# Product keys on one core: a reordered pair loop, 16-bit rank matching, and remainders made by POOL

## What was changed

In the loop over pairs:

- TensorE turns the first tile's codes after the first activation step (before: the second) and makes the second tile's similarities one step earlier. The first weight group no longer waits until all GELUs are done; the second one does. The next pair's first similarities stand between the weight groups of the first tile. All four weight groups of the second tile stand among the first outputs, ahead of rows 23, 24, 26 and 28, and the second tile's outputs go to the bank in which the codes are turned.
- ScalarE normalizes the next pair after the 11th GELU, makes the exponentials behind the last GELU, and then rounds the pair's high part.
- POOL makes the two remainders (low parts); VectorE made them before.
- VectorE compares the ranks and multiplies by the keys in fp16 (`match`, with copies `rank_twice` and `best_key_half` of the inputs), and sums the eight numbers by three additions of halves in place of one reduction. Some buffers move between the shared words and buffers of their own. The first residual comes behind all of the second tile's weights.

```diff
@@ -2208,22 +2208,23 @@
         ko = s.sb("ko", [P, R, D])
         kept = s.sem("kept")
         xb, taken = shared.take(taken, (KD, 2 * P))
-        match, taken = shared.take(taken, (2, PICKS, TOP))
+        match = s.sb("match", [P, 2, PICKS, TOP], F16)
+        rank_twice = s.sb("rank_twice", [P, 2, PICKS, 2], F16)
+        best_key_half = s.sb("best_key_half", [P, 2, H, TOP], F16)
         sums, taken = shared.take(taken, (H, TOP, TOP))
         codes, taken = shared.take(taken, (3, 2, PICKS))
         xb_pair = [s.sb(f"xb_pair_{part}", [P, KD, 2 * P], F32R) for part in ("high", "low")]
         hT_pair = [s.sb(f"hT_pair_{part}", [P, KD, 2 * P], F32R) for part in ("high", "low")]
         spare = s.sb("spare", [1, 1])
         ints = s.sb("ints", [P, P], mybir.dt.int32)
-        iota = s.sb("iota", [P, P])
-        best = s.sb("best", [P, 2, H, TOP])
+        best, taken = shared.take(taken, (2, H, TOP))
         best_key = s.sb("best_key", [P, 2, H, TOP], U32)
-        pick = s.sb("pick", [P, H, TOP])
+        pick, taken = shared.take(taken, (H, TOP))
         pick_at = s.sb("pick_at", [P, H, TOP], U32)
         rank = s.sb("rank", [P, 2, PICKS], U32)
         index = s.sb("index", [P, 2, PICKS], U32)
         high = s.sb("high", [P, 2, PICKS], U32)
-        weight = s.sb("weight", [P, H, TOP])
+        weight, taken = shared.take(taken, (H, TOP))
         weight_sum = s.sb("weight_sum", [P, H])
         iota_half = s.sb("iota_half", [P, P], F16)
         code_twice = s.sb("code_twice", [P, 2, HALF, 2], F16)
@@ -2233,7 +2234,7 @@
         sim_bank = [s.ps(f"sim{n}", [P, 512]) for n in range(2)]
         act_bank = [s.ps(f"act{n}", [P, 512]) for n in range(2)]
         g_bank = [s.ps(f"g{n}", [P, 512]) for n in range(2)]
-        out_bank = s.ps("out", [P, 2, D])
+        out_bank = s.ps("out", [P, D])
         turn_bank = s.ps("turn", [P, 512])
 
         iota_made = s.sem("iota_made")
@@ -2258,7 +2259,8 @@
         act_used = [s.counting(f"act_used{q}", R // 4) for q in range(2)]
         out_ready = s.counting("out_ready", 2)
         out_used = [s.counting(f"out_used{t}", 1) for t in range(2)]
-        PICK_LINKS, HOT_LINKS = 11, 3
+        PICK_LINKS, HOT_LINKS = 14, 3
+        TURN_AT, SIMS_AT, SECOND_AT = 0, 3, (23, 24, 26, 28)
         first_links = Chain(s.sem("first_links"))
         links = Chain(s.sem("links"), 2 * (PICK_LINKS + HOT_LINKS))
         block = s.block()
@@ -2275,11 +2277,33 @@
 
         @block.gpsimd
         def _(pool):
+            def xb_remainder(i):
+
+                if exists(i):
+                    pool.wait_ge(xb_high, i + 1)
+                    pool.tensor_tensor(xb_pair[1][:, :, :], xb[:, :, :], xb_pair[0][:, :, :], ALU.subtract).then_inc(xb_low, 1)
+
+            def pair_remainder(i):
+
+                if exists(i):
+                    pool.wait_ge(h_high, i + 1)
+                    pool.tensor_tensor(hT_pair[1][:, :, :], h_pair[:, :, :], hT_pair[0][:, :, :],
+                                       ALU.subtract).then_inc(h_low, 1)
+
             pool.iota(ints[:, :], pattern=[[1, P]], base=0, channel_multiplier=0).then_inc(iota_made, 1)
+            xb_remainder(0)
+            pair_remainder(0)
+            for i in pairs_but_last(pool):
+                xb_remainder(i + 1)
+                pair_remainder(i + 1)
 
         def weight_bank(m, q):
 
             return (g_bank if m % 2 == 0 else act_bank)[q]
+
+        def out_of(t):
+
+            return out_bank[:, :] if t == 0 else turn_bank[:, 0:D]
 
         def batch_norm(act, n):
 
@@ -2292,7 +2316,11 @@
             xb_links.begin(n)
             xb_links.link(act, last)
             act.copy(xb_pair[0][:, :, :], xb[:, :, :]).then_inc(xb_high, 1)
-            act.copy(hT_pair[0][:, :, :], h_pair[:, :, :]).then_inc(h_high, 1)
+
+        def round_pair(act, n):
+
+            if exists(n):
+                act.copy(hT_pair[0][:, :, :], h_pair[:, :, :]).then_inc(h_high, 1)
 
         def rows_of(step):
 
@@ -2320,6 +2348,8 @@
                 n = 2 * i + t
                 pe.wait_ge(codes_ready, n + 1)
                 pe.wait_ge(codes_copied.sem, codes_copied.at(n, 0))
+                if t == 0:
+                    pe.wait_ge(out_used[1].sem, out_used[1].at(i, 0))
                 for m in range(3):
                     last = pe.transpose(turn_bank[:, m * P:(m + 1) * P],
                                         codes[:, m, :, :].rearrange("p a n -> p (a n)"), ident[:, :])
@@ -2346,14 +2376,14 @@
                     n = 2 * i + t
                     pe.wait_ge(hot_ready, n + 1)
                     pe.wait_ge(col_ready.sem, col_ready.at(n, 1))
-                    for q in range(2):
-                        pe.wait_ge(act_used[q].sem, act_used[q].at(i, R // 4))
 
                 def weight_group(t, m):
                     n = 2 * i + t
                     for q in range(2):
                         if m >= 2:
                             pe.wait_ge(g_used[q].sem, g_used[q].at(n, m - 1))
+                        if m == 1 and t == 0:
+                            pe.wait_ge(act_used[q].sem, act_used[q].at(i, R // 4))
                     for j in range(GT):
                         for part in range(2):
                             for q in range(2):
@@ -2371,35 +2401,30 @@
                     pe.wait_ge(out_used[t].sem, out_used[t].at(i, 0))
                     for r in range(R):
                         between(r)
-                        last = pe.matmul(out_bank[:, t, :], gel[:, r, t * P:(t + 1) * P], ko[:, r, :],
+                        last = pe.matmul(out_of(t), gel[:, r, t * P:(t + 1) * P], ko[:, r, :],
                                          start=(r == 0), stop=(r == R - 1))
                     last.then_inc(out_ready.sem, 1)
 
                 def second_weights(r):
-                    if r == 24:
+                    if r == SECOND_AT[0]:
                         start_weights(1)
-                        weight_group(1, 0)
-                    if r == 28:
-                        weight_group(1, 1)
-                    if 24 <= r < 28:
-                        similarities(i + 1, 0, r - 24)
+                    if r in SECOND_AT:
+                        weight_group(1, SECOND_AT.index(r))
 
                 pe.wait_ge(h_low, i + 1)
                 for u in range(16):
                     activations(u)
-                    if u == 1:
+                    if u == TURN_AT:
                         turn_codes(i, 0)
-                    if 4 <= u < 8:
-                        similarities(i, 1, u - 4)
+                    if SIMS_AT <= u < SIMS_AT + 4:
+                        similarities(i, 1, u - SIMS_AT)
                 start_weights(0)
                 for m in range(GU):
                     weight_group(0, m)
+                    similarities(i + 1, 0, m)
                 turn_codes(i, 1)
                 pe.wait_ge(kept, 32)
                 outputs(0, second_weights)
-                weight_group(1, 2)
-                weight_group(1, 3)
-                pe.wait_ge(out_used[0].sem, out_used[0].at(i, 1))
                 outputs(1, lambda r: None)
 
         @block.scalar
@@ -2412,6 +2437,7 @@
                 act.activation(weight[:, :, :], weight[:, :, :], ACT.Exp).then_inc(weight_exp, 1)
 
             batch_norm(act, 0)
+            round_pair(act, 0)
             exponentials(0, 0)
             for i in pairs_but_last(act):
                 act.wait_ge(out_ready.sem, out_ready.at(i, 0))
@@ -2420,10 +2446,11 @@
                     act.wait_ge(act_ready[q], 8 * i + u // 2 + 1)
                     act.activation(gel[:, rows_of(u):rows_of(u) + 2, :].rearrange("p r t -> p (r t)"), act_bank[q][:, :],
                                    ACT.Gelu).then_inc(act_used[q].sem, 1)
-                    if u == 13:
-                        exponentials(i, 1)
-                act.wait_ge(sims_ready, 2 * i + 2)
-                batch_norm(act, i + 1)
+                    if u == 10:
+                        act.wait_ge(sims_ready, 2 * i + 2)
+                        batch_norm(act, i + 1)
+                exponentials(i, 1)
+                round_pair(act, i + 1)
                 exponentials(i + 1, 0)
 
         @block.vector
@@ -2464,17 +2491,25 @@
                 chain.link(dve, dve.tensor_single_scalar(rank[:, 1, :], pick_at[:, :, :].rearrange("p h k -> p (h k)"), 7,
                                                          ALU.bitwise_and))
 
+                dve.tensor_copy(best_key_half[:, :, :, :], best_key[:, :, :, :])
+                chain.link(dve, dve.tensor_copy(rank_twice[:, :, :, :],
+                                                rank[:, :, :].unsqueeze(3).broadcast_to([P, 2, PICKS, 2])))
                 chain.link(dve, dve.tensor_tensor(
-                    match[:, :, :, :].rearrange("p a n k -> p (a n) k"),
-                    rank[:, :, :].rearrange("p a n -> p (a n)").unsqueeze(2).broadcast_to([P, 2 * PICKS, TOP]),
```

(41 more changed lines are left out.)

## The computation

```python
def _L0_ffn_ref(inputs, gamma, beta, w_q, keys, key_in, key_out):
    b, n, d = inputs.shape
    h, nk, _, kd = keys.shape            # 8 heads, 64 keys, 2 halves, 128 wide
    k = 8
    x = inputs.reshape(b * n, d)
    mu = jnp.mean(x, axis=0)
    var = jnp.mean(jnp.square(x - mu), axis=0)
    xn = (x - mu) * jax.lax.rsqrt(var + BN_EPS) * gamma + beta
    q = (xn @ w_q.T).reshape(b, n, 2, h, kd).transpose(2, 0, 1, 3, 4)
    sim = jnp.einsum('pbnhd,hkpd->pbnhk', q, keys)
    s, i = jax.lax.top_k(sim, k)
    sx, sy = (s[0], s[1])
    ix, iy = (i[0], i[1])
    all_scores = (sx[..., :, None] + sy[..., None, :]).reshape(b, n, h, k * k)
    all_idx = (ix[..., :, None] * nk + iy[..., None, :]).reshape(b, n, h, k * k)
    scores, pk = jax.lax.top_k(all_scores, k)
    idx = jnp.take_along_axis(all_idx, pk, axis=-1)
    o = jnp.einsum('bnd,bnhkd->bnhk', inputs, key_in[idx])
    o = jax.nn.gelu(o, approximate=False) * jax.nn.softmax(scores, axis=-1)
    return jnp.einsum('bnhk,bnhkd->bnd', o, key_out[idx])
```

## The kernel as it stood

| | |
|---|---|
| time, median of 3 runs | 2084.04 us (2083.3 to 2089.79) |
| profiled execution | 2087.83 us, span 2085.8 us |
| TensorE (PE) busy | 1865.2 us, 89% |
| VectorE (DVE) busy | 1339.2 us, 64% |
| ScalarE (ACT) busy | 669.6 us, 32% |
| GpSimd (POOL) busy | 155.3 us, 7% |
| mean granted TensorE clock | 0.94 |
| 609 to 1221 us alone | PE 551.2, DVE 460.2, ACT 128.6, POOL 0.0 us; granted clock 0.90 |

### Profiler output for the unedited kernel

How to read it: one execution, slowest core, us unless ns; L and a number is a source line. 1 busy time by engine, 2 the same in 40 slices (tenths; PEclk the granted TensorE clock), 3 DMA queues, 4 the chain that set the end, 5 groups by cost and what they waited for, 6 DMA issues and landing times. The chain is left out here.

```text
span 2085.8 us, 43672 instructions
## 1 busy us (share of the span) xinstructions
PE 1865.2 (89%) x16819; PEld 1564.1 (75%) x16819; DVE 1339.2 (64%) x3551; ACT 669.6 (32%) x1520; POOL 155.3 (7%) x109
## 2 busy tenths in 40 slices
PE   6999998799668898898898967877899999999998
PEld 5877886566567787887787845556688888888887
DVE  4555555377676787787777735665576666666664
ACT  3444344244530220220220214543532332323232
POOL 0000000110000000000000015751000000000000
PEclk9999999799878898898998989998999999999999
DMA  4000000221140000000000030000111101111101
GB/s 153 1 1 0 0 0 1 67 61 41 46 87 3 7 7 2 7 7 3 7 7 2 2 103 13 0 1 27 26 31 16 30 15 30 16 29 19 26 0 41
DMA packets 139318, 48.60 MB, mean 23 GB/s; under 512 B 108178, under 2 KB 138418, under 8 KB 139186
## 3 DMA queue, kind: packets, MB, share of 16 engines
q1 hardware_dynamic: 139186, 46.66, 9.9%
HBM read 42.43 MB, written 4.19 MB: 22 GB/s over the span
## 5 line engine op out<-in xcount | busy, mean ns | idle before, releaser
L2374 PE MATMUL f_out<-f_ko,f_gel 128*128 128x256 f32 x1024 | 264.8, 420 | 19.8 <-DVE f_gel L2545 15.8
L2374 PEld LDWEIGHTS f_out<-f_ko,f_gel 128*128 128x128 f32 x1024 | 215.8, 213 | 59.4 <-DVE f_gel L2545 19.9
L2736 ACT ACTIVATE m_silu<-m_gate 128x512 f32<-128x512 f32 x136 | 81.6, 600 | 379.5 <-PE m_gate L587 379.5
L2817 DVE TENSOR_TENSOR m_act_up<-m_silu,m_up 128x512 f32<-128x512 f32 x136 | 93.5, 687 | 168.9 <-PE m_up L587 124.9
L2801 DVE SCALAR_TENSOR_TENSOR g_x<-m_y,m_combine,g_x 128x256 f32<-128x256 f32 x272 | 118.9, 479 | 51.7 <-PE m_y L587 50.2
L233 ACT ACTIVATE a_prob<-a_score,a_neg_max 128x128 f32<-128x128 f32 x256 | 90.7, 367 | 170.0 <-DVE a_neg_max L223 170.0
L2421 ACT ACTIVATE f_gel<-f_act 128x512 f32<-128x512 f32 x128 | 75.6, 598 | 126.2 <-PE f_act L587 87.4
L587 PE MATMUL f_act<-f_hT_pair_high,f_kiT_high 128*128 128x256 f32 x384 | 109.0, 284 | 0.0
L587 PE MATMUL f_act<-f_hT_pair_high,f_kiT_low 128*128 128x256 f32 x384 | 107.3, 279 | 0.0
L587 PE MATMUL f_act<-f_hT_pair_low,f_kiT_high 128*128 128x256 f32 x384 | 107.2, 279 | 0.0
L2807 DVE TENSOR_TENSOR m_hidden_low<-m_act_up,m_hidden_high 128x512 fp32r<-128x512 f32 x136 | 93.2, 685 | 1.5
(11 more groups left out here) (377 smaller groups left out, 4877.2 us busy)
## 6 DMA issues: line engine op xcount, KB each, us to landing
f_gel<-in_L_ffn_key_in SPq DMA_DIRECT2D x16, 256.0 KB, 4.7
f_ko<-in_L_ffn_key_out SPq DMA_DIRECT2D x2, 2048.0 KB, 18.6
g_shared<-in_ctx SPq DMA_DIRECT2D x8, 256.0 KB, 2.7
fp_wq_nat<-in_L_ffn_w_q SPq DMA_DIRECT2D x8, 256.0 KB, 3.1
h_kept<-fp_hT SPq DMA_DIRECT2D x8, 256.0 KB, 2.7
g_shared<-h_kept SPq DMA_DIRECT2D x8, 256.0 KB, 3.1
g_ctx_next<-in_ctx SPq DMA_DIRECT2D x8, 256.0 KB, 2.7
g_ctx_all<-in_ctx SPq DMA_DIRECT2D x1, 2048.0 KB, 10.5
```

What stands on the lines that cost most here:

```text
L2374: last = pe.matmul(out_bank[:, t, :], gel[:, r, t * P:(t + 1) * P], ko[:, r, :], start=(r == 0), stop=(r == R - 1))
L2736: act.activation(silu[:, m, :], gate_bank[m][:, :], ACT.Silu).then_inc(silu_ready[m].sem, 1)
L2817: dve.tensor_tensor(act_up[:, m, :], silu[:, m, :], up_bank[m][:, :], ALU.mult) \
```

## Timing with the edit

The edit saved 2.2% of the run time.

The changed kernel took 2040.07 us (median; 2034.9 to 2041.42), against 2085.21 us for the kernel before in the same comparison. The ratio is 0.9776, with a 95% interval of 0.9752 to 0.98: faster by 2.2%, 45 us. Forecast were 2010 us and a range of 1994 to 2038 us. The way was right, the size was not: about three fifths of the forecast gain came, and the time lies 2 us outside the range.

A forecast was written before the change was run, and what follows sets the result against it. TensorE was taken to bound each pair of token tiles; gains of 12.2 us a pair, less 1.5 us for late codes and 1.5 us for the clock, left 9.2 us, times eight 74 us: 2010 us, range 1994 to 2038 us.

The forecast's parts named there:

- TensorE bounds the pair, and VectorE's shorter chain lies off its path: Product-key loop: TensorE limits each pair of token tiles; VectorE's 1.23 us operations may lose a third to a half, off TensorE's path.
- The addition that the shorter chain would help the wait in the weight phase: Weight phase: VectorE's halved sums and the remainders leaving it shorten TensorE's wait there; no size of its own given.
- No wait for the last GELU, 1.9 us: Before the first weight matmuls: TensorE starts them without the last GELU, saving 1.9 us a pair.
- Four similarity steps filling the weight phase, 3.2 us: Four similarity steps of 0.8 us each move into the waits of the weight phase, saving 3.2 us a pair.
- Spread weight groups, 1.8 us: Second tile's weights are spread between outputs, ending TensorE's 1.8 us wait for VectorE ahead of the second outputs.
- A clock that stays up, 5.3 us, less 1.5 us for falls that remain: Both outputs: filled gaps may keep TensorE's clock up, 3.0 and 2.3 us a pair; 1.5 us off for some pairs.
- 1.5 us taken back for late exponentials and one-hot rows: Deducted per pair: exponentials now behind the last GELU, one-hot rows ready only about when the second weights want them.
- gain terms of 12.2 us: Sum per pair before deductions: 1.9 us GELU wait, 3.2 us similarities, 1.8 us second-output wait, 5.3 us clock.
- Times eight: Whole loop: the net gain of 9.2 us a pair, times eight, gives 74 us.
- Slower only if the exponentials and POOL delay every pair by more than all gains: Later exponentials and POOL's remainders against VectorE's memory traffic cost 1.4 us a pair beyond gains: 2095 us; slower 0.03.

## Review

### Why the forecast had the way right and the size wrong

The main cause of the measured gain is the new order of the loop, above all the next pair's similarity matmuls moved from the outputs into the phase in which TensorE makes the first tile's weights (the weight phase) and waits for VectorE. With everything changed but the 16-bit match and sum, the kernel took 2036.87 us, ratio 0.977 to the kernel before, the same as with it (0.9776). With the 16-bit part alone it took 2085.36 us, ratio 1.0006. With only the four similarity steps put back among the outputs it took 2061.93 us, ratio 0.9868, and a pair took 75.06 us in place of 71.77: 3.3 us of the 6.8 us that a pair gained (78.59 to 71.77). The gain is smaller than forecast because VectorE began to multiply by the weights too late: with that undone the kernel took 2012.6 us, ratio 0.9663.

Point by point:

- *TensorE bounds the pair, and VectorE's shorter chain lies off its path.* Right. The match fell from 1226 to 692 ns, and taking it back or doing it alone changed nothing. The addition that the shorter chain would help the wait in the weight phase was wrong: in the changed kernel VectorE waits for the exponentials right behind that work, 1.51 us. Nor did the halved sums shorten anything: three additions take as long as the one reduction of 1.22 us.
- *No wait for the last GELU, 1.9 us.* Right: the 1.92 us ahead of the first weight matmul are gone, and activations with the wait behind them fell from 29.13 to 27.43 us. They stayed at 27.39 us with the exponentials back behind the 14th GELU, so the first weight group without that wait is enough.
- *Four similarity steps filling the weight phase, 3.2 us.* Right: with them put back among the outputs a pair took 3.3 us more.
- *Spread weight groups, 1.8 us.* The 1.82 us wait ahead of the second outputs is gone, and returned when the last two groups were put back. The kernel then took 2045.27 us, ratio 0.9797 (0.9761 to 0.9834), not clearly more than with the spread; the lower clock also ended earlier in its weight phase, which took 10.69 us in place of 11.43. Not settled.
- *A clock that stays up, 5.3 us, less 1.5 us for falls that remain.* Half wrong. The second outputs take 13.98 us, not 15.74. But the clock still falls to 0.50 in the weight phase of every pair, and not of some (in the pair that was read from about 847 to 854 us), behind a wait of TensorE. The 5.3 us were also 1.1 us too large: the forecast took 0.21 us for a record at the upper clock, and it is 0.22 (46 records in 10.17 us where the clock never fell, 64 in 13.98), so the slow clock in the outputs of the kernel before cost 13.08 - 48 x 0.221 = 2.47 us and 15.74 - 13.98 = 1.76 us, 4.2 us together.
- *1.5 us taken back for late exponentials and one-hot rows.* This is the step that failed. VectorE started the multiplications late by 1.51 us (the wait for the exponentials, which the forecast had named; most of it is ScalarE's table load of 1.28 us between the last GELU and them) and by a further 1.08 us that no term of the sum held: the two small operations that scale the weights took 1.44 us in place of 0.36, beside POOL's remainder of 1.30 us. TensorE then idled 1.93 us ahead of the third weight group, and the lower clock stretched what came behind. The weight phase took 11.43 us, and 8.48 us once both delays were gone. That kernel, with the exponentials behind the 14th GELU and the pair's remainder on VectorE, took 2012.6 us, ratio 0.9663. So of the gain terms of 12.2 us, 78.59 - 68.05 = 10.5 us came, and 1.1 us of the difference is the clock term above. What had to be taken back was 12.2 - 6.8 = 5.4 us, not 3.0: 3.7 us of it were the late codes, for which the forecast had 1.5.
- *Times eight.* Too much: the six inner pairs gained 6.8 us each, but the first one 4.6 us and the last one, which has no next pair, 5.0 us, so the whole loop gained 50.5 us and not 54.6, and the span outside the loop became 4.4 us longer. That the kernel with both delays undone comes within 3 us of the 2010 us forecast is therefore in part luck: its inner pairs gained 10.5 us, and the forecast had 9.2.
- *Slower only if the exponentials and POOL delay every pair by more than all gains.* The mechanism was real, and named only as a way to the other side. Its price should have stood in the sum: with POOL's remainder of the pair moved back to VectorE and nothing else, the kernel took 2023.36 us, ratio 0.9708.

The change gave POOL that remainder to relieve VectorE of 0.68 us, in a place where VectorE had time. POOL got it the moment ScalarE had rounded the pair, which is when VectorE's two small operations stand on TensorE's path. The trace shows the coincidence in each of the seven pairs that have a next one: the first of the two operations starts just before POOL's and is not held up, the second takes 1.29 to 1.30 us. In the kernel with this remainder on VectorE none takes more than 0.3 us, and their mean is 222 ns. The Trainium skill, in "SBUF — State Buffer" under "Who interferes with whom", says that a VectorE instruction with two SBUF inputs contends with a GpSimd instruction that reads SBUF, that the port pair they share is an exclusive lock, and that the order of issue decides who blocks. The trace agrees: the second scaling reads two SBUF operands, overlaps POOL's remainder and ended at 845.45 us, 0.08 us after it, while the index searches beside POOL's other remainder, at 836.30 us, have one input and kept their 220 ns.

Some things stay open. Of the 50.5 us saved in the loop 4.4 us are missing in the span. Some 1.8 us of this are seen in the next stage, where its second four matmuls of 512 columns took 3.78 us in place of 1.98; this rests on one profile of each kernel. It was not tried to leave POOL its remainder but to have it start later. And the remainder of the normalized tokens on POOL, the earlier normalization on ScalarE and the codes turned earlier were not taken back one by one, so their shares are not known.

### What to carry to other kernels

Independent matmuls pay most when they are put where TensorE waits for another engine: here four steps of 0.8 us each cost 0.6 us in the weight phase, and 3.9 us among the outputs. When work moves to another engine, look not at whether that engine has time but at what the others do at the moment it will start, and put a delay on the path into the sum twice, once as itself and once as the clock that TensorE can lose behind its wait: 1.08 us of VectorE's time were 2.25 us of the pair. A shorter chain of small operations gives nothing where the engine then waits for an input, so read the wait behind it first.

### What the runs showed of the hardware

- A POOL operation of 1.30 us on two SBUF operands stopped a VectorE operation on two SBUF operands until it was over (a pair of them took 1.44 us in place of 0.36), and left VectorE operations on one input alone (index searches, 220 ns with and without it).
- A table load of ScalarE between GELU and Exp took 1.28 us, and so did the one back.
- The fp16 match on 1024 numbers took 692 ns against 1226 ns in 32 bits, but the halving additions that replaced one reduction of 1220 ns took 412 ns in the mean for the first two and 390 ns for the third: together the same time. The two copies into 16 bits came on top, 227 and 286 ns.
- With an idle stretch of 1.93 us in the weight phase the granted clock fell to 0.50, in it or up to 2.2 us behind it, in all seven pairs of the changed kernel that have it, in six of seven without the 16-bit part, and in five of seven with two weight groups behind the outputs. With one of 0.85 us at the same place it stayed at 1.00 in six of seven pairs; in the seventh it fell with another idle stretch, of 1.08 us, in the same weight phase. One of 1.82 us ahead of the second outputs was followed by the lower clock in the kernel before and not when the last two weight groups were put back. So the length of the wait alone doesn't tell.
- The 64x32 matmuls of the weight groups took nearly the same time at either clock (0.96 us for 64 of them at 1.00, 1.04 us at 0.50), where a 512-column matmul went from 0.49 to 0.79 us.
